# Two expert layers of a two-block model on one Trainium2 core: dense experts, or only the two that each token chose

## The chip, the cores and the metric

The kernel runs on one core of a Trainium2 chip. Its time is the device time of one execution in microseconds (us); lower is better. Everything is 32-bit float, apart from a few bf16 masks. 2048 tokens of width 128 go through four layers.

## The reference

```python
x = x + linear_attention(layernorm(x))     # layer A: 8 sequences of 256 tokens, 16 heads
x = x + experts_0(layernorm(x))            # layer B, called f below
x = x + attention_block(layernorm(x))      # layer C: softmax attention, 16 heads of 8, and an MLP 128-512-128
x = x + experts_1(layernorm(x))            # layer D, called m below
# experts_0: 8 experts and 1 shared, hidden width 176, two chosen of eight for each token
h = silu((x @ w1[e] + b1[e]) * (x @ w3[e] + b3[e]));  y[e] = h @ w2[e] + b2[e]
y = sum over the 2 chosen e of rw[t, e] * y[e]  +  shared(x)
# experts_1: 8 experts and 1 shared, hidden width 512, two chosen of eight, no biases
y[e] = gelu(x @ routed_up[e]) @ routed_down[e]
y = x + shared(x) + sum over the 2 chosen e of gates[t, e] * y[e]
```

The gates of the six experts that a token did not choose are zero, so a kernel may compute all eight experts and multiply by zero, or only the two chosen.

## The kernel before

The program is written out engine by engine: TensorE, VectorE (DVE), ScalarE (ACT), GpSimd (POOL) and the DMA queue of SyncE (SP) each run a fixed list of instructions in order, and semaphores tie them together. There is no planner; the order in the text is the order on the engine.

The first 745 us are layer A, a software pipeline over the eight sequences (`for it in range(-2, SEQS)`, three sequences in flight). Its result goes to DRAM by sequence, in the output tensor. Then `pair_layers(it, more)` runs four times, each time for a pair of sequences: 512 tokens, in four chunks of 128 (G = 4). A turn of `pair_layers` does, in this order on TensorE:

- layer B, dense. `up_tile(p, k)`, k = 0 to 13: 14 tiles of hidden units (8 experts with 128 units each, 4 tiles that hold the remaining 48 units of two experts, 2 for the shared one), each with two matmuls of 512 tokens (L1393, w1 and w3). ACT adds b3 (`gate_of_tile`, L817), DVE adds b1 and multiplies (`product_of_tile`, L2100), ACT applies Silu to two tiles (L823). Then the down products, four chunks by nine experts (L1572 and L1573 for the routed ones, L1582 to L1584 for the shared one), and DVE adds the eight outputs with their weights (L2250). For the first pair the up tiles are spread over the last two iterations of layer A.
- two normalisations and layer C: `turn_tokens`, q/k/v (L1622), rotation on DVE (L2275 to L2279), turning of q and k (L1634), scores in six units (`scores`, L1658 and L1664) each with a row maximum on DVE (`tensor_reduce`, L2287), the transposed scores with Exp on ACT (`turned_scores`, `values`, L1696, L1700, L1723, ACT L1022), the projection (L1773), the MLP (L1783, L1788).
- layer D: the router (L1545) and nine experts, `up(p, e, banks)` (four matmuls of 512 tokens, L1595), ACT Gelu (`hidden`, L984, four of 128x512), `down` (16 matmuls of 128x128, L1605), DVE `accumulate` (L2221).

So that TensorE has work while layer C waits for DVE and ACT, six of the nine m experts of a pair are put off into the next turn: expert 3 after the merge, experts 4 to 6 between the score units, 7 after the projection, 8 after the MLP (`FIRST_LATE`, `SCORE_LATE`, `PROJ_LATE`, `MLP_LATE`). The first turn has nothing to put there and calls `keep_busy`, matmuls whose result nobody reads (L1069). The last turn computes all nine at its end. All weights are in SBUF by 720 us. POOL computes the inverse roots of the normalisations (L543) and some additions, and is idle nearly all the time after layer A.

```python
def up(p, e, banks):
    for i in range(HT1):
        pe.matmul(ps[:, banks[i], :], m_up[:, e, i * P:(i + 1) * P], hT_m, ...)
def down(p, e, bank, half, chunks=range(G)):
    for c in chunks:
        for i in range(HT1):
            mm = pe.matmul(ps[:, bank, c * P:(c + 1) * P], hid1[half][:, i, c * P:(c + 1) * P], m_down[:, e, i, :], ...)
```

Of the kernel before, what the change touches and what calls it, by code (L numbers as in the profile page):

```python
# [6 lines left out]
F32 = mybir.dt.float32  # L7
BF16 = mybir.dt.bfloat16
ALU = mybir.AluOpType
# [4 lines left out]
P = 128  # L14
SEQS, SEQ = 8, 256
CH = SEQ // P
# [27 lines left out]
C_END = C_RESET + G * E  # L44
# [9 lines left out]
NORMS = ((0, G), (0, CH), (0, CH), (CH, G), (CH, G), (0, G), (0, G))  # L54
N_LN, N_HT, N_RT = len(NORMS), 4, 2
# [6 lines left out]
EXPERTS = E + 1  # L62


UP_BANKS = (0, 1, 2, 3)
FIRST_LATE, SCORE_LATE, PROJ_LATE, MLP_LATE = 3, (4, 5, 6), 7, 8
FIRST_UP, FIRST_DOWN = (0, 1, 0, 1), 6
SCORE_UP, SCORE_DOWN = (4, 5, 4, 5), (6, 7, 3)
PROJ_UP, PROJ_DOWN = (1, 2, 3, 5), 6
MLP_DOWN = 5  # L70
# [13 lines left out]
FIRST_TURN, FIRST_LOGITS = (0, 7), (2, 6)  # L84
UP_ORDER = (*range(E, E + 4), *range(E), E + 4, E + 5)
AHEAD = 1
DOWN0 = (4, 0, 2, 4)
ARENA = 44032
AT_MIX, AT_REST = 11520, 13568
AT_PAIR = AT_MIX + UP0 * P  # L90

def constants():
# [16 lines left out]
    c[:, C_RESET:] = 1  # L112
    c[:, C_RESET:C_END:E] = 0
# [19 lines left out]
def program(nc, t, out):  # L133
# [10 lines left out]
    with ExitStack() as ctx:  # L144
# [11 lines left out]
        reset = con[:, C_RESET:C_END]  # L156
# [11 lines left out]
        w3 = sb("w3", [P, UP0 * P])  # L168
        b1 = sb("b1", [P, UP0])
        b3 = sb("b3", [P, UP0])  # L170
        w2 = sb("w2", [P, E + 1, P])
        w2r = sb("w2r", [P, E + 1, P])
# [11 lines left out]
        h_tok = sb("h_tok", [P, G, P])  # L184
# [7 lines left out]
        taken = {1: 0, 2: AT_PAIR}  # L192
# [25 lines left out]
        m_up = carve(1, [E + 1, HT1 * P], at=0)  # L218
        m_down = carve(1, [E + 1, HT1, P], at=(E + 1) * HT1 * P)
        a_w = 2 * (E + 1) * HT1 * P  # L220
        a_wqkv = carve(1, [3 * P], at=a_w)
        a_wo = carve(1, [P], at=a_w + 3 * P)
        a_w1 = carve(1, [HT1 * P], at=a_w + 4 * P)
        a_w2 = carve(1, [HT1, P], at=a_w + 8 * P)
        assert a_w + 12 * P <= AT_MIX
        w_mix = carve(1, [MIX * P])
        w1 = carve(1, [UP0 * P], at=AT_MIX)
# [37 lines left out]
        logit = sb("logit", [P, G, E])  # L265
        rmax = sb("rmax", [P, G])
        rexp = sb("rexp", [P, G, E])
        rsum = sb("rsum", [P, G])
        score = sb("score", [P, G, E])
        biased = sb("biased", [P, G, E])  # L270
        top = sb("top", [P, G, 8])
        over2 = sb("over2", [P, G, E])
        is2 = sb("is2", [P, G, E])
        rank = sb("rank", [P, G, E])
        room = sb("room", [P, G])
        rw = sb("rw", [P, G, E + 1])
        gates = sb("gates", [P, G, E])
# [2136 lines left out]
```

## Time and profile before

| | |
|---|---|
| median of 3 runs | 1462.49 us (1462.07 to 1467.66) |
| profiled execution, first to last instruction (span) | 1459.5 us |
| median less that span | 3.0 us |
| TensorE busy, matmuls | 1289.2 us (88%) |
| DVE, ACT, POOL busy | 917.6, 691.8, 313.2 us |
| mean granted TensorE clock | 0.928 of full speed |
| DMA | 17.72 MB moved, mean 12 GB/s |

The profile belongs to one execution. A busy TensorE is not TensorE at its peak, since matmuls overlap; the profile shows next to each stretch the clock that TensorE was granted, as a share of 2.4 GHz (1.2 GHz is 0.5). "Idle before, releaser" is what an engine waited for ahead of an instruction. The tool's start times are from the span's start.

### The profile page before, as it was taken

The page shows a single profiled execution, that of the slowest core. Times are in us where ns is not written, and L with a number is a line of the kernel's source. Part 1 is how long each engine was busy: PE and PEld are TensorE (multiplying, and loading weights), DVE is VectorE, ACT ScalarE, POOL GpSimd, SP SyncE. Part 2 cuts the span into 40 slices and gives each one's busy share as a digit, 9 for nine tenths or more (in the row PEclk, how much of TensorE's full clock was granted, in tenths as well). Part 3 has the DMA queues.
Part 4 walks back from the last instruction along what each step waited for, and adds up shares of the span by engine and source line. Part 5 has one row for each costly group of instructions (what it writes and reads, how often), then busy time and mean ns, then how long its engine had stood idle before and what let it go on. Part 6 is the DMA issues. An engine that isn't in the chain of part 4 may idle for free.

```text
span 1459.5 us, 27412 instructions
## 1 busy us (share of the span) xinstructions
PE 1289.2 (88%) x11270; PEld 915.4 (63%) x11270; DVE 917.6 (63%) x2381; ACT 691.8 (47%) x1322; POOL 313.2 (21%) x234
## 2 busy tenths in 40 slices
PE   4778899898989899888987889898998989989898
PEld 3455667676666667676774546765666657666576
DVE  6897989999999999885446234543346323453321
ACT  3656474655557474644421435234453344534442
POOL 4241432625162342624120010000000000000100
PEclk8878889898989999887997899999999999999999
DMA  2100000000000000010400000000000000000000
GB/s 81 52 2 4 2 1 12 2 12 2 12 2 12 2 2 8 2 40 2 159 4 8 1 1 1 8 1 1 8 1 8 1 1 8 1 1 2 1 8 8
DMA packets 15068, 17.72 MB, mean 12 GB/s; under 512 B 2567, under 2 KB 13216, under 8 KB 14560
## 3 DMA queue, kind: packets, MB, share of 16 engines
q1 hardware_dynamic: 12768, 14.09, 2.9%
q8 instruction: 89, 1.46, 0.4%
q0 software_dynamic: 576, 1.76, 0.4%
q10 hardware_dynamic: 1600, 0.12, 0.1%
q14 instruction: 35, 0.29, 0.1%
HBM read 13.87 MB, written 2.10 MB: 11 GB/s over the span
## 4 chain that ended last, share of the span: by engine, by line
PE 56%; DVE 30%; ACT 6%; issue 4%; POOL 3%; DMA 1%; ACTq 0%; DVEq 0%; POOLq 0%
PE ps L1595 8%; PE ps L1605 8%; PE ps L1393 6%; DVE arena L1874 5%; DVE arena L1972 4%; DVE arena L1975 4%; ACT arena L1022 3%; PE ps L1286 2%; DVE arena L2250 2%; PE ps L1228 2%; PE ps L1299 2%; PE ps L1147 2%; PE ps L1664 2%; PE ps L1700 2%; DVE arena L1945 2%
## 5 line engine op out<-in xcount | busy, mean ns | idle before, releaser
L984 ACT ACTIVATE arena<-ps 128x512 f32<-128x512 f32 x144 | 85.2, 597 | 179.1 <-PE ps L1595 179.1
L1874 DVE SCALAR_TENSOR_TENSOR arena<-ps,conv_w,arena 128x255 f32<-128x255 f32 (+2 forms) x384 | 162.5, 475 | 9.5 <-ACT arena L686 4.9
L543 POOL TENSOR_TENSOR rstd<-var_eps,half_power 128x2 f32<-128x2 f32 (+1 forms) x28 | 23.3, 833 | 606.1 <-DVE var_eps L1845 606.1
L1605 PEld LDWEIGHTS ps<-arena 128*128 128x128 f32 x1152 | 132.6, 192 | 24.8 <-issue 9.9
L1605 PE MATMUL ps<-arena 128*128 128x128 f32 x1152 | 136.9, 277 | 7.1 <-ACT arena L984 4.1
L1595 PE MATMUL ps<-arena 128*128 128x512 f32 x288 | 132.7, 606 | 0.0
L2221 DVE SCALAR_TENSOR_TENSOR arena<-ps,gates,arena 128x128 f32<-128x128 f32 x128 | 36.0, 345 | 114.7 <-PE ps L1605 114.1
L537 POOL TENSOR_SCALAR arena<-arena 32x1024 f32<-32x1024 f32 x32 | 88.5, 2765 | 52.8 <-DVE arena L1986 50.7
L1972 DVE TENSOR_TENSOR arena<-arena 128x30 f32<-128x30 f32 (+14 forms) x240 | 94.8, 395 | 7.3
L2287 DVE TENSOR_REDUCE arena<-ps 128x8 f32<-128x2048 f32 (+1 forms) x24 | 54.8, 2292 | 63.3 <-PE ps L1664 63.3
L1975 DVE TENSOR_TENSOR arena<-arena 128x30 f32<-128x30 f32 (+14 forms) x240 | 83.9, 349 | 8.2
L524 POOL TENSOR_TENSOR o_rstd<-ssq,half_power 128x16 f32<-128x16 f32 x16 | 47.0, 2939 | 193.9 <-DVE ssq L2013 193.9
L1130 PE MATMUL ps<-arena 128*128 128x256 f32 x256 | 80.2, 448 | 9.4 <-DVE arena L1874 8.0
L1595 PEld LDWEIGHTS ps<-arena 128*128 128x128 f32 x288 | 50.9, 192 | 59.9 <-issue 44.2
L665 ACT ACTIVATE arena<-ps,log_beta 128x128 f32<-128x128 f32 x256 | 72.8, 368 | 26.5 <-PE ps L1147 26.2
L2100 DVE SCALAR_TENSOR_TENSOR arena<-ps,b,arena 128x512 f32<-128x512 f32 x56 | 41.5, 749 | 64.4 <-ACT arena L817 64.3
L508 POOL TENSOR_TENSOR arena<-con,log_decay 128x512 f32<-128x512 f32 x64 | 65.4, 1040 | 36.8 <-PE ps L1147 23.0
L1286 PE MATMUL ps<-arena 128*128 128x64 f32 x512 | 66.2, 290 | 5.8 <-DVE arena L1947 5.6
L1286 PEld LDWEIGHTS ps<-arena 128*128 128x128 f32 x512 | 64.7, 206 | 10.1 <-issue 8.5
L1147 PE MATMUL ps<-arena,con 128*128 128x512 f32 x128 | 69.9, 629 | 0.0
L1022 ACT ACTIVATE arena<-ps 128x512 f32<-128x512 f32 x96 | 49.5, 602 | 36.6 <-PE ps L1700 36.6
L686 ACT ACTIVATE arena<-ps,conv_w 128x256 f32<-128x256 f32 x128 | 51.6, 486 | 29.7 <-PE ps L1130 29.1
(250 smaller groups left out, 2857.2 us busy)
## 6 DMA issues: line engine op xcount, KB each, us to landing
arena<-in_routed_up SPq DMA_DIRECT2D x1, 2048.0 KB, 9.3
arena<-in_routed_down SPq DMA_DIRECT2D x1, 2048.0 KB, 12.9
x_ln<-in_x SPq DMA_DIRECT2D x8, 128.0 KB, 2.2
arena<-in_w_mix SPq DMA_DIRECT2D x1, 1024.0 KB, 7.3
x_in<-in_x SPq DMA_DIRECT2D x8, 128.0 KB, 2.6
out_x<-x_res SPq DMA_DIRECT2D x8, 128.0 KB, 1.9
arena<-out_x SPq DMA_DIRECT2D x4, 256.0 KB, 3.1
out_x<-arena SPq DMA_DIRECT2D x4, 256.0 KB, 2.2
```

Source lines behind the costliest of these rows:

```text
L537: pool.tensor_scalar(um[r, :, r], uc[r, :, :], -1.0, None, ALU.mult).then_inc(s["um_blocks"], 1)
L984: act.activation(hid1[half][:, i, :], ps[:, banks[i], :], ACT.Gelu).then_inc(s["mgelu"], 1)
L1022: act.activation(probsT[u % 2][:, j, :], ps[:, 4 + j, :], ACT.Exp).then_inc(s["probs_ready"], 1)
L1130: mm = pe.matmul(ps[:, PAIR_BANK[p], j * SEQ:(j + 1) * SEQ], w_mix[:, m * P:(m + 1) * P], hT3[:, f % 3, :], start=True, stop=True)
L1147: pe.matmul(ps[:, k % 2, :], beyond, gm[k % NB], start=False, stop=True, skip_group_check=True)\
L1286: mm = pe.matmul(ps[:, 5 + g, h * DH:(h + 1) * DH], um[:, VH * c + v, :], v_tok[:, c, v, :], start=True, stop=True)
L1393: mm = pe.matmul(ps[:, up_bank(p, k) + j, :], w[:, i * P:(i + 1) * P], hT0[:, :], start=True, stop=True)
L1595: pe.matmul(ps[:, banks[i], :], m_up[:, e, i * P:(i + 1) * P], hT_m, start=True, stop=True)\
L1605: mm = pe.matmul(ps[:, bank, c * P:(c + 1) * P], hid1[half][:, i, c * P:(c + 1) * P], m_down[:, e, i, :], start=(i == 0), stop=(i == HT1 - 1))
L1874: ins = dve.scalar_tensor_tensor(conv_tile(f, m)[:, sh:SEQ], ps[:, PAIR_BANK[p], j * SEQ:(j + 1) * SEQ - sh], conv_w[:, m, TAPS - 1 - sh:T ...
L1972: me.did(dve.tensor_tensor(tmp, inv[:, j + 1:BLOCK, j:j + 1].to_broadcast([P, rows, j]), inv[:, j:j + 1, 0:j].to_broadcast([P, rows, j]), ...
L1975: me.did(dve.tensor_tensor(inv[:, j + 1:BLOCK, 0:j], inv[:, j + 1:BLOCK, 0:j], tmp, ALU.subtract))
```

## The change

Both expert layers are rewritten so that only the chosen experts are computed. Layer A is untouched but for what is put between its last steps. Per expert layer and group of tokens (seven groups: f of pair 0, f of pair 1, f of pairs 2 and 3 together, m of each pair):

1. `route` as before, then TensorE `counts` (three matmuls with triangular masks) and DVE `places` (25 small instructions with waits between them) work out, for every token, the two rows of a list sorted by expert, every expert's part rounded up to 128 rows, and for every tile of 128 rows the expert that it belongs to.
2. POOL `scatter`: two indirect DMAs per chunk write the 128 token rows to their places in a DRAM list (`sent`).
3. A group of c chunks has 2c + 7 tiles, whatever the routing: 15, 15, 23 for f and 15 in each of four m groups, 113 in all. Per tile POOL `weights` gathers the weights of its expert from a table in DRAM (128 rows of 2832 bytes for f, 362 KB; of 4096 bytes for m, 524 KB) into a ring of five; SP loads the token rows in blocks of four tiles; TensorE turns them, makes four up products of 128x128 and two (f) or four (m) down products; DVE copies the turned tokens and (f) makes two products; ACT makes (f) two additions, one Silu and one copy or (m) one Gelu of 128x512 and one copy; SP stores the result rows in DRAM (`made`).
4. POOL `fetch`: two indirect gathers per chunk bring each token's two result rows back, and DVE `combine` adds them with their gates, two instructions per chunk.

The tables and the zeroed lists are written at run time by SP, at iteration 0 of layer A (`expert_tables`, about 30 DMAs in one queue, about 14 MB written). The shared experts stay dense. f of pairs 0 and 1 comes before the first attention turn, f of pairs 2 and 3 inside turn 0, m of pair i - 1 inside turn i, m of the last pair after the last turn. The calls of `keep_busy` in the four turns are gone. Norms ahead of attention of pair i + 1 move into turn i. Its core (cut):

```diff
+GROUPS = (("f", (0,)), ("f", (1,)), ("f", (2, 3)), ("m", (0,)), ("m", (1,)), ("m", (2,)), ("m", (3,)))
+TILES = tuple(2 * c + E - 1 for c in CHUNKS)
+XS_RING, XT_RING, W_RING, HID_RING = 3, 4, 5, 3
+LAG = {"f": 2, "m": 1}
+SLOTS = (
+    {"u0": (0, 2), "u1": (2, 5), "u2": (5, 8), "u3": (8, 11), "u4": (11, 14), "u5": (14, 17), "proj": (17, 20), "mlp": (20, 23)},
+    {"u2": (0, 1), "u3": (1, 3), "u4": (3, 5), "u5": (5, 7), "proj": (7, 11), "mlp": (11, 15)},
...
@@ POOL
+            def scatter(g, lo, hi):
+                kind, pairs = GROUPS[g]
+                pool.wait_ge(s["slots_ready"], g + 1)
...
+                for c in range(lo, hi):
...
+                    for slots in (slot_high, slot_low):
+                        pool.indirect_dma_start(
+                            out=sent[g], out_offset=bass.IndirectOffsetOnAxis(ap=slots[:, col:col + 1], axis=0),
...
+            def weights(g, lo, hi):
...
+                for k in range(lo, hi):
+                    j = TILE0[g] + k
+                    after(pool, "down_psum", j - W_RING + 1)
+                    pool.indirect_dma_start(
+                        out=w_ring[:, j % W_RING, 0:width], out_offset=None, in_=table,
+                        in_offset=bass.IndirectOffsetOnAxis(ap=row_of[:, j:j + 1], axis=0),
...
+            def fetch(g):
...
+                for c in range(CHUNKS[g]):
...
+                    for k, slots in enumerate((slot_high, slot_low)):
+                        pool.indirect_dma_start(
+                            out=fetched[:, c, k, :], out_offset=None, in_=made[g],
...
@@ POOL, last iteration of layer A
+                if it == SEQS - 1:
+                    scatter(0, 0, 1)
...
                     for b in range(NB):
                         weighted(i, b)
+                if it == SEQS - 1:
+                    scatter(0, 1, CHUNKS[0])
+                    weights(0, 0, W_RING)
                 if has_i:
                     root_of_squares(i, 0)
...
+            weights(0, W_RING, 10)
+            inverse_root("f", 2)
+            scatter(1, 0, CHUNKS[1])
+            weights(0, 10, 11)
+            inverse_root("f", 3)
+            weights(0, 11, TILES[0])
+            weights(1, 0, W_RING)
+            fetch(0)
...
+            weights(1, 8, TILES[1])
+            scatter(2, 0, CHUNKS[2])
+            weights(2, 0, W_RING)
+            fetch(1)
...
@@ TensorE
+            def tiles(g, lo, hi):
+                lag = LAG[GROUPS[g][0]]
+                for k in range(lo, hi):
...
+                    up_tile(g, k)
+                    if k + 2 < TILES[g]:
+                        turn_tile(g, k + 2)
+                    if k >= lag:
+                        down_tile(g, k - lag)
...
+            def turn(i):
+                turn_tokens(i, 1, 3, h_a, "a4")
...
+                    up_m(i - 1)
+                    counts(2 + i)
+                    down_m(i - 1)
+                    pe.wait_ge(s["slots_ready"], 3 + i)
                 for c in range(G):
+                    turn_qk(i, c)
                 for u in range(UNITS):
+                    scores(i, u)
...
+                    slot(f"u{u}")
...
@@ DVE, the end
+            for i in range(PAIRS):
+                turn(i)
+            places(me, LAST_GROUP)
+            add_shared(PAIRS - 1)
+            dve.wait_ge(s["shared_added"], PAIRS)
+            combine(me, LAST_GROUP - 1)
+            tiles(LAST_GROUP, 0, TILES[LAST_GROUP])
+            combine(me, LAST_GROUP)
```

On DVE a turn begins with rotation of chunks 0 and 1, `places` of the pair before, rotation of chunks 2 and 3, the addition of the shared expert and (from turn 2 on) `combine` of the pair before that, and then the row maxima.

## Rows read from the trace of the kernel before

**Rows 1.** The page, chain that ended last, by engine.

```profile
PE 56%; DVE 30%; ACT 6%; issue 4%; POOL 3%; DMA 1%; ACTq 0%; DVEq 0%; POOLq 0%
```

**Rows 2.** Stretches: length; busy of PE, PEld, DVE, ACT, POOL; clock, DMA share, GB/s.

```profile
0.00:745.40 745.40, 643.33 (x6644) 473.76 (x6645) 629.55 (x1492) 416.83 (x875) 275.86 (x195) 0.89 0.06 20
745.40:776.80 31.40, 23.62 (x181) 19.99 (x179) 16.76 (x71) 2.52 (x3) 2.78 (x4) 0.97 0.04 12
776.80:860.80 84.00, 70.66 (x607) 42.83 (x608) 31.41 (x64) 28.81 (x52) 5.78 (x5) 0.85 0.00 1
860.80:884.40 23.60, 23.60 (x132) 17.03 (x133) 7.79 (x41) 10.56 (x16) 1.02 (x1) 0.94 0.00 1
884.40:1061.20 176.80, 162.66 (x1163) 110.83 (x1162) 75.84 (x236) 73.21 (x118) 9.59 (x10) 0.98 0.01 4
...
1238.50:1392.60 154.10, 139.21 (x1031) 93.57 (x1031) 67.87 (x194) 63.20 (x102) 8.58 (x9) 0.99 0.00 1
1392.60:1459.50 66.90, 63.20 (x361) 45.78 (x360) 12.55 (x52) 22.98 (x39) 0.00 (x0) 1.00 0.03 9
```

**Rows 3.** Groups by line: busy us, mean ns of one | idle before.

```profile
L1605 PE MATMUL ps<-arena 128*128 128x128 f32 x1152 | 136.9, 277 | 7.1 <-ACT arena L984 4.1 <-DVE arena L2250 3.0
L1595 PE MATMUL ps<-arena 128*128 128x512 f32 x288 | 132.7, 606 | 0.0
...
L1393 PE MATMUL ps<-hT,arena 128*128 128x512 f32 x112 | 59.1, 610 | 0.0
...
L1572 PE MATMUL ps<-w,arena 128*128 128x128 f32 x256 | 49.6, 275 | 1.1 <-DVE arena L2100 1.1
```

**Rows 4.** Four more stretches, in the columns of rows 2.

```profile
787.00:806.00 19.00, 17.99 (x167) 11.90 (x167) 13.57 (x6) 2.06 (x5) 0.00 (x0) 0.64 0.00 1
806.00:838.00 32.00, 26.27 (x313) 14.52 (x311) 5.25 (x14) 16.43 (x31) 0.00 (x0) 0.89 0.01 2
947.00:978.00 31.00, 28.58 (x241) 18.02 (x240) 14.02 (x8) 7.96 (x14) 0.00 (x0) 1.00 0.00 1
978.00:1011.00 33.00, 28.92 (x356) 19.97 (x355) 7.52 (x23) 17.37 (x32) 0.00 (x0) 0.95 0.01 1
```

**Rows 5.** DVE in order of time: start, length; first and last step of a router, of 19.

```profile
1039.00 0.19 DVE L2054 TENSOR_REDUCE rmax<-ps 128x4 f32<-128x32 f32 x1 [1.05 <-PE ps L1545]
...
1042.33 0.19 DVE L2092 TENSOR_TENSOR gates<-score,is 128x32 f32<-128x32 f32 x1
```

**Rows 6.** Groups by line that carry the prices of DVE and ACT work.

```profile
L984 ACT ACTIVATE arena<-ps 128x512 f32<-128x512 f32 x144 | 85.2, 597 | 179.1 <-PE ps L1595 179.1
...
L2287 DVE TENSOR_REDUCE arena<-ps 128x8 f32<-128x2048 f32 (+1 forms) x24 | 54.8, 2292 | 63.3 <-PE ps L1664 63.3
...
L2221 DVE SCALAR_TENSOR_TENSOR arena<-ps,gates,arena 128x128 f32<-128x128 f32 x128 | 36.0, 345 | 114.7 <-PE ps L1605 114.1 <-DVE arena L2221 0.5
...
L1000 ACT ACTIVATE arena<-ps 128x128 f32<-128x128 f32 x16 | 4.4, 277 | 12.5 <-PE ps L1622 12.5
```

**Rows 7.** POOL in order of time: direct DMAs that it issues, and a normalisation step.

```profile
35.11 0.81 POOL L480 DMA_DIRECT2D w<-in_w  x1
...
37.51 0.56 POOL L480 DMA_DIRECT2D gate_w<-in_gate_w  x1
...
722.28 2.92 POOL L524 TENSOR_TENSOR o_rstd<-ssq,half_power 128x16 f32<-128x16 f32 x1 [15.53 <-DVE ssq L2013]
```

**Rows 8.** DVE in order of time: the same four instructions, twice.

```profile
1014.62 3.14 DVE L1851 TENSOR_SCALAR h_tok<-arena,mv,rstd 128x128 f32<-128x128 f32 x4 [1.12 <-POOL rstd L543]
...
1032.29 1.12 DVE L1851 TENSOR_SCALAR h_tok<-arena,mv,rstd 128x128 f32<-128x128 f32 x4 [1.13 <-POOL rstd L543]
```

**Rows 9.** DMA issues: KB each, us from issue to landing.

```profile
arena<-in_routed_down SPq DMA_DIRECT2D x1, 2048.0 KB, 12.9
...
out_x<-arena SPq DMA_DIRECT2D x4, 256.0 KB, 2.2
```

**Rows 10.** One stretch with the weight loads in it, in the columns of rows 2.

```profile
700.00:720.00 20.00, 20.00 (x158) 15.50 (x157) 7.71 (x12) 5.94 (x9) 2.37 (x4) 1.00 0.76 290
```

More of the change, by code:

```diff
@@ new lines, in _, with load_table @@
+            tiles(0, 6, 11)
+            turned_f(2)
+            tiles(0, 11, TILES[0])
+            turned_f(3)
+            tiles(1, 0, 2)
+            router(2)
+            tiles(1, 2, TILES[1])
+            for h in range(2):
+                gate_shared(2, h, 6 + h)
+            for h in range(2):
+                hidden_shared(2, h)
+            tables = [2]
+            def load_table(function):
+                act.wait_ge(s["act_step"], tables[0])
+                act.activation(act_pad[:, :], act_pad[:, :], function, scale=0.0).then_inc(s["act_step"], 1)
+                tables[0] += 1
@@ new lines, in turn @@
+                for k in range(HT1):
+                    act.wait_ge(s["fup_psum"], i * (HT1 + 1) + k + 1)
+                    act.activation(hid1[:, k, :], ps[:, k, :], ACT.Gelu, bias=a_b1[:, k:k + 1]).then_inc(s["fgelu"], 1)
+                slot("mlp")
+                turned(i, 3, 3)
+                router(3 + i)
+            act.wait_ge(s["w_c_in"], 16 * 12)
+            for i in range(PAIRS):
+                turn(i)
+            hidden_m(PAIRS - 1)
+            tiles(LAST_GROUP, 0, TILES[LAST_GROUP])
@@ L1816, in _ @@
+                mm.then_inc(s["fup_psum"], 1)
+                slot("mlp")
+                turn_tokens(i, 3, 3, tokens_m(i), "n6")
+                route_m(i)
+            for i in range(PAIRS):
+                turn(i)
+            up_m(PAIRS - 1)
+            counts(LAST_GROUP)
+            down_m(PAIRS - 1)
+            pe.wait_ge(s["shared_added"], PAIRS)
+            tiles(LAST_GROUP, 0, TILES[LAST_GROUP])
         @block.vector
@@ L2068, in route @@
+                if kind == "f":
+                    me.did(dve.tensor_tensor(biased[:, 0:n, :], score[:, 0:n, :], over_heads(gate_b[:, :], n), ALU.add))
                     me.settle()
-                    chosen = biased
+                    ranked = biased
                 dve.memset(pad[:, :], 0.0)
-                for c in range(G):
-                    me.did(dve.max(top[:, c, :], chosen[:, c, :]))
+                for c in range(n):
+                    me.did(dve.max(top[:, c, :], ranked[:, c, :]))
@@ new lines, in turn @@
+                if i >= 2:
+                    dve.wait_ge(s[f"sent{(1 + i) % 2}"], 16 * SENT[1 + i])
+                norm(me, "n6", i, x, tokens_m(i))
+                slot("mlp")
+                dve.wait_ge(s["h_ready"], NORM_NO["n6", i])
+                me.did(dve.tensor_tensor(x, x, tokens_m(i), ALU.add))
+                me.settle()
+                route(me, 3 + i)
+            for i in range(PAIRS):
+                turn(i)
+            places(me, LAST_GROUP)
+            add_shared(PAIRS - 1)
```

1629 lines of the change are left out of this document (944 added, 685 removed), and 2 rows, old and new, of the table SLOTS.

## The prediction

> **What bounds the kernel now.** I read the chain that ended last first [rows 1]: TensorE holds 56% of it, DVE 30%, ACT 6%, DMA 1%. That is a mean over unlike stages, so I cut the span at the landmarks of the program [rows 2]. Until 745.4 us layer A runs; the experts hardly touch it. Then come the merge of the first pair (31.4 us), its attention turn from q/k/v to router (84.0), three m experts (23.6), a full turn of 176.8 in which TensorE is busy 162.7, a second one like it (177.3, from 1061.2), the third up to its router (154.1), and the last nine m experts (66.9, TensorE busy 63.2). From 884.4 on TensorE bounds the kernel at a clock of 0.98 to 1.00, and the experts are what it does. POOL works 9.6 us in a turn of 177 and DMA is idle: these two the change will load.
>
> How much is expert work? L1595 takes 132.7 us and L1605 136.9 [rows 3]. L1393 has a twin of its size for the other weight, and L1572 too, so layer B takes about 2 x 59 + 2 x 50 = 218. In all 488 us of TensorE. Per 128 columns the rows give 132.7/288/4 = 0.115 us and 136.9/1152 = 0.119, so a 128x128 product costs as much as a quarter of a 512-wide one, and small tiles lose nothing there; I use 0.12.
>
> **What TensorE gets back.** An f tile has 7 products (one turn, four up, two down): 0.84 us; an m tile 9: 1.08. 53 f tiles make 45 us, 60 m tiles 65, shared experts about 40. So 150 instead of 488: some 340 us of 1460 leave TensorE. This is the ceiling, not the gain, because the turn without experts is a chain through DVE and ACT. The trace has that turn: the first pair has no experts to fill with, and it takes 84.0 us from q/k/v to router [rows 2], where a full turn takes 176.8. The change can hardly go below 84 per turn.
>
> **Prices of what is new.** POOL issues 64 scatters, 113 weight gathers and 64 fetches, 241 indirect DMAs. No row shows one. Direct DMAs hold POOL 0.56 us, 0.81 with 7 KB to a partition; the longest POOL instruction of this program is 2.92 [rows 7]. An indirect one has to read 128 indices and make each address, so it is above the direct one: I take 1.2 us, twice the small one, and keep 0.56 and 2.9 as ends. A weight gather moves 0.52 MB (m) or 0.36 (f). While the weights came in, DMA ran at 290 GB/s [rows 10], which gives 1.8 and 1.25 us; the slowest large load made 2 MB in 12.9 us [rows 9], which gives 3.2 and 2.3. I take the fast end. A landing adds about 2 us: 256 KB to DRAM take 2.2 [rows 9]. A load for a slot of the ring of five can start once the tile five back is finished; that is 1.2 + 1.8 + 2 = 5 us over four tiles, 1.25, for m, so the transfer's 1.8 sets an m tile; and 1.2 + 1.25 + 2 over three tiles, 1.5, for f, to which I add 0.6 because four engines hand each f tile on in turn: 2.1, an estimate.
>
> The Trainium skill, page "DMA: Bandwidth & Descriptors", section "Anatomy of one DMA — SWDGE (gpsimd) path", fits a POOL-issued DMA as 2.0 us plus its bytes over 436 GB/s; by that an m gather is 3.2 us, an estimate from the page, and an m tile nearer 1.5 us than 1.8, some 5 us less in the sum.
>
> ACT: an f tile needs two additions of 128x128 and a copy (0.28 each [rows 6]) and a Silu of 256 columns (some 0.45 between 0.277 and 0.597), 1.3 us; an m tile one Gelu (0.597) and a copy, 0.9. DVE: a copy (0.3) and, for f, two products (0.345 each): 1.0 us for f, 0.3 for m. `places` is 25 small DVE instructions. A router's 19 take 3.5 us [rows 5], so `places` takes 5 to 6, 4 until the slots are out. `route` stays at 3.5.
>
> **The sum, stretch by stretch.**
>
> 1. Layer A, 745 becomes 757. POOL gets 13 indirect DMAs (15.6 us) ahead of the root of the last sequence's first chunk; it was idle 15.5 us there [rows 7], but the scatter can only begin after `places`, so about 10 of them show, and two `places` less a router on DVE add 2. The tables: SP writes about 14 MB while SP's next DMAs (a store of a result, the next inputs) queue behind them in one ring. At 290 GB/s this is 50 us, at a quarter of that (short rows of 256 to 512 bytes, some of 4) 200. Inputs are loaded an iteration of 82 us ahead. I take nothing and keep 0 to 40.
> 2. From there to the first q/k/v, 31 becomes 58: 24 f tiles are left of the 30 of groups 0 and 1, at 2.1 us = 50; shared expert and turn, 8. DVE has 10 us of norms f, 24 of tiles, 13 of norms ahead of attention, 17 of routing: about the same 60, partly in the way. POOL has 41 DMAs = 49 us plus roots: as long.
> 3. Turn 0, 84 becomes 128. The shared expert of pair 3 stands before the turning of q and k: +8. Each of six score units holds three f tiles: row maximum 2.29 [rows 6] and three tiles of DVE work, about 5.3, plus 1.2 of score matmuls: 6.5 against the 3 us of rows 4 (19 us for six): +20. POOL still has fetch(1) ahead of the next gathers: +8. Six more tiles behind attention: +8.
> 4. Turns 1, 2 and 3, each from router to router: 108. Head, 24: transpose and q/k/v 7, shared up products with their Gelu table load 4, counts, then `places` 5.5 on DVE between two rotations, the slots wait, turning of q and k, 0.7 and 2.8 for shared addition and `combine`. Scores with seven m tiles, 25 (31 before [rows 4]). Soft maximum and values 32 to 33 as in both rows 4. Projection, MLP, normalisations with eight tiles, 26. Scatter (8 x 1.2 = 10), landing and the first gathers end about 30 us after the router, as the third unit (the first with a tile) begins: this hides, just. Then 3 x 108 = 324 instead of 23.6 + 176.8 + 177.3 + 154.1 = 531.8.
> 5. The tail, 67 becomes 72. Nothing runs beside it: router and slots 10, scatter 10, landing and loading 5, 15 tiles at 1.8 = 27, store 2, fetch 10 + 2, `combine` 3, final store 3. The dense tail that it replaces needed no round trip.
>
> 757 + 58 + 128 + 324 + 72 = 1339. TensorE now works in bursts. Its clock was 0.64 in the unfilled score stretch and 1.00 in the filled one of the next pair [rows 4], that is a mix of 1.2 and 2.4 GHz after thin work; `keep_busy` is gone. Half clock makes an m tile 2.1 us; 20 us over all turns is my estimate of what shows. 1359, and 3.0 outside the span of this one execution (median 1462.5 less span 1459.5): **1362 us**.
>
> **A port shared by DVE and POOL.** Four normalising instructions took 3.14 us while POOL worked beside them and 1.12 when it did not [rows 8]. The twelve norms in the pipeline of turns 1 to 3 and before could each lose 2 us to POOL: bounded by 0 and 24, in the 20 above. The Trainium skill says on "SBUF — State Buffer", section "Who interferes with whom", that a DVE copy or tensor_scalar of this kind takes the port pair that POOL needs to write descriptors, and each blocks the other wholly; the trace agrees on the DVE side (3.14 beside 1.12), and no run here shows the POOL side.
>
> **The rivals.**
>
> POOL's queue is the bound (slower). Place: between the scatter of group 0 and the first score unit of turn 0 POOL has 75 indirect DMAs in order, and in the tail 16 lie bare. Each 1 us more per DMA costs 13 + 62 there, some 10 in each of turns 1 to 3 (scatter on the way to the first tile), 16 in the tail and, over 1.8 us, the pace of its 15 tiles: 120 or more. At 2.0 us the gain is gone (1362 + 97 = 1459); at 2.5 it is about 1515. For it: nothing in the trace prices an indirect DMA, and the norms' roots wait in the same queue. Against it: the direct ones at 0.56. By the rule of the Trainium skill's page "SBUF — State Buffer" descriptor writing would be held up beside DVE copies in this queue; that is this rival by another cause.
>
> The clock falls (still faster). If all four turns run near the 0.64 of the thin stretch, tiles (15 x 1 us) and the attention products add about 15 us more a turn: 1362 + 60 = 1422.
>
> Better cover. A price near 0.6 and turns near the 84 us of the unfilled one (95): 39 from the turns, 10 from the tail, some from the start: 1305.
>
> The change doing less than it says is hardly one: the tile count is fixed at 113 whatever the routing, and 49 of those are rounding; it is in the sum.
>
> **How the numbers follow.** Forecast case 0.57, better cover 0.12, clock 0.10: all faster. POOL's queue 0.21, of which 0.04 falls within 0.5% (7 us, about what a measurement of this kernel can tell from no change) and 0.17 above. The range goes down to 1290, past the better case, and up to 1475, into the POOL case, since its price is the widest bound; about 0.05 and 0.13 stay outside.
>
> **What would show it.** Right: POOL's indirect DMAs at 1.0 to 1.4 us; a turn of 105 to 115 between routers with TensorE busy about 65%; the tail near 72, led by POOL and DMA; 120 to 140 for turn 0, led by DVE. Wrong: indirect DMAs of 2 us or more, TensorE waiting for w_ring in the score units, an input wait around 260 us behind the tables, layer A ending after 770, or a clock near 0.6 through the turns.

## The result, and the profile after

The change makes the kernel **slower: 1543.54 us** (1540.03 to 1545.70, 4 runs) against 1463.68 us of the kernel before on the same chip, a ratio of 1.0535 with a 95% interval of 1.0513 to 1.0558. The prediction was 1362, 1290 to 1475.

The page of the changed kernel: span, busy times, the chain that ended last (compare [rows 1]), and the groups by line that the steps spoke of.

```profile
span 1543.8 us, 28311 instructions
...
PE 1187.1 (77%) x10951; PEld 914.2 (59%) x10983; DVE 917.4 (59%) x2516; ACT 669.8 (43%) x1450; POOL 542.1 (35%) x465
...
DMA packets 89540, 99.75 MB, mean 65 GB/s; under 512 B 14983, under 2 KB 73104, under 8 KB 89280
...
PE 40%; DVE 27%; issue 17%; ACT 6%; DMA 4%; POOL 3%; SPq 0%; ACTq 0%; POOLq 0%; DVEq 0%
...
L1693 PE MATMUL ps<-arena 128*128 128x128 f32 x904 | 154.0, 325 | 45.5 <-issue 23.7
...
L1704 PE MATMUL ps<-arena 128*128 128x128 f32 x692 | 113.1, 308 | 5.7 <-ACT arena L1068 5.7
...
L1680 PE MATMUL ps<-con,arena 128*128 128x128 f32 x113 | 38.9, 344 | 97.2 <-DMA arena<-sent 40.1
...
L711 POOL DMA_INDIRECT arena<-table_m,row_of x60 | 60.2, 1003 | 107.0 <-PE ps L1704 97.1
...
arena<-sent SPq DMA_DIRECT2D x23, 256.0 KB, 5.2
made<-arena SPq DMA_DIRECT2D x23, 256.0 KB, 3.0
```

L1693 are the up products of a tile, L1704 the down products, L1680 its transposition, L711 the weight gathers, `sent` and `made` the sorted rows and their results. TensorE was freed of 102 us, not of 340, and its share of the chain fell from 56% to 40%, while "issue" and DMA took 21% in place of 5%. The span cut at the landmarks of the prediction (columns as in [rows 2]):

```profile
745.40:781.30 35.90, 25.75 (x184) 24.06 (x182) 16.70 (x56) 10.63 (x29) 11.44 (x8) 0.87 0.14 41
781.30:905.70 124.40, 67.88 (x387) 59.69 (x385) 46.54 (x192) 36.74 (x109) 57.13 (x59) 0.74 0.36 106
905.70:1056.90 151.20, 112.57 (x898) 86.14 (x900) 61.34 (x180) 60.52 (x151) 39.11 (x40) 0.86 0.27 80
1056.90:1190.30 133.40, 102.83 (x875) 78.05 (x877) 52.95 (x175) 46.34 (x90) 44.43 (x45) 0.86 0.28 87
...
1449.90:1543.80 93.90, 44.67 (x309) 40.97 (x309) 16.48 (x76) 18.16 (x37) 38.97 (x39) 0.76 0.42 132
```

Turns 2 and 3 are 129.8 us each. Against the five terms:

| stretch | forecast | measured | w1_split, below |
|---|---|---|---|
| 1 layer A ends | 757 | 781.3 | 775.8 |
| 2 to the first q/k/v | 58 | 124.4 | 106.0 |
| 3 turn 0 | 128 | 151.2 | 132.5 |
| 4 turns 1 to 3 | 324 | 393.0 | 346.9 |
| 5 tail | 72 | 93.9 | 83.6 |

No stretch is as forecast, and in none is an engine busy throughout: TensorE has 55% of stretch 2 and 77% of turn 1. What TensorE waited for over the whole span (the waits by line: us in total, times, longest):

```profile
PE ps L1680 <- DMA arena<-sent: 40.1, 11, 6.0
PE ps L1680 <- DVE arena L2472: 38.0, 16, 6.4
PE ps L1693 <- issue: 23.7, 5, 8.0
PE ps L1459 <- DVE arena L2272: 22.0, 8, 7.4
PE ps L1680 <- issue: 19.1, 1, 19.1
```

There are three kinds of wait of a tile, each for a piece of work that stood behind other work in a queue: a load of sorted rows (40.1), the copy of the last turned tile by VectorE, L2472 (38.0), and weights, put down to "issue" when the gather was late (23.7). L1459 is layer A's own, and the 19.1 is the tail's wait for its first tile. One case of the third kind, POOL in order of time (start, length, idle before in brackets):

```profile
784.77 1.05 POOL L686 TENSOR_TENSOR rstd<-var_eps,half_power 128x4 f32<-128x4 f32 x1
786.03 1.10 POOL L699 DMA_INDIRECT sent<-h_f,slot_high  x1 [0.20 <-issue]
787.43 0.99 POOL L699 DMA_INDIRECT sent<-h_f,slot_low  x1 [0.30 <-issue]
...
795.14 0.98 POOL L699 DMA_INDIRECT sent<-h_f,slot_low  x1 [0.30 <-issue]
796.43 1.05 POOL L711 DMA_INDIRECT arena<-table_f,row_of  x1 [0.30 <-issue]
805.09 1.04 POOL L686 TENSOR_TENSOR rstd<-var_eps,half_power 128x4 f32<-128x4 f32 x1 [7.61 <-DVE var_eps L2120]
806.32 1.13 POOL L711 DMA_INDIRECT arena<-table_f,row_of  x1 [0.20 <-issue]
```

and TensorE beside it:

```profile
792.64 0.61 PE L1704 MATMUL ps<-arena 128*128 128x128 f32 x4
800.25 2.04 PE L1693 MATMUL ps<-arena 128*128 128x128 f32 x8 [6.99 <-DMA arena<-table_f,row_of]
802.08 0.42 PE L1680 MATMUL ps<-con,arena 128*128 128x128 f32 x1
802.30 1.06 PE L1704 MATMUL ps<-arena 128*128 128x128 f32 x4
803.15 1.06 PE L1622 MATMUL ps<-con,h_f 128*128 128x128 f32 x4
810.33 2.04 PE L1693 MATMUL ps<-arena 128*128 128x128 f32 x8 [6.12 <-issue]
```

The gather of 796.43 stood behind eight scatters; the next one, of 806.32, behind a norm's root that itself waited for VectorE until 805.1. TensorE stood 7.0 and 6.1 us. Its next four products (eight instructions) took 2.04 us at a granted clock of 0.50, which is 1.2 GHz, where the same four take 1.06 at 1.00.

### The profile page after: what moved, and what is told of

Read it like the earlier page. It is cut to its first block, busy times and chain, and to the rows that moved or that the text cites. A ratio compares the mean times of both kernels' runs of the same rounds, so it can differ in the third digit from the quotient of the medians.

```text
span 1543.8 us, 28311 instructions
## 1 busy us (share of the span) xinstructions
PE 1187.1 (77%) x10951; PEld 914.2 (59%) x10983; DVE 917.4 (59%) x2516; ACT 669.8 (43%) x1450; POOL 542.1 (35%) x465
## 4 chain that ended last, share of the span: by engine, by line
PE 40%; DVE 27%; issue 17%; ACT 6%; DMA 4%; POOL 3%; SPq 0%; ACTq 0%; POOLq 0%; DVEq 0%
PE ps L1693 7%; PE ps L1704 4%; DVE arena L2162 4%; DVE arena L2260 4%; DMA arena<-sent 3%; DVE arena L2263 3%; PE ps L1537 2%; PE ps L1937 2%; PE ps L1479 2%; PE ps L1550 2%; PE ps L1398 2%; DVE arena L2233 1%; PE ps L1381 1%; PE ps L1680 1%; DVE arena L2235 1%
## 5 line engine op out<-in xcount | busy, mean ns | idle before, releaser
L1693 PE MATMUL ps<-arena 128*128 128x128 f32 x904 | 154.0, 325 | 45.5 <-issue 23.7
L1693 PEld LDWEIGHTS ps<-arena 128*128 128x128 f32 x904 | 139.2, 235 | 56.0 <-issue 50.8
L2472 DVE COPY arena<-ps 128x128 f32<-128x128 f32 x113 | 32.6, 289 | 179.7 <-PE ps L1680 165.7
L1704 PE MATMUL ps<-arena 128*128 128x128 f32 x692 | 113.1, 308 | 5.7 <-ACT arena L1068 5.7
L1680 PE MATMUL ps<-con,arena 128*128 128x128 f32 x113 | 38.9, 344 | 97.2 <-DMA arena<-sent 40.1
L1704 PEld LDWEIGHTS ps<-arena 128*128 128x128 f32 x692 | 102.6, 222 | 7.5 <-ACT arena L1057 4.8
L1061 ACT ACTIVATE arena<-ps 128x512 f32<-128x512 f32 x60 | 35.8, 597 | 159.4 <-PE ps L1693 159.4
L711 POOL DMA_INDIRECT arena<-table_m,row_of x60 | 60.2, 1003 | 107.0 <-PE ps L1704 97.1
L711 POOL DMA_INDIRECT arena<-table_f,row_of x53 | 54.1, 1020 | 99.9 <-PE ps L1704 92.6
L1680 PEld LDWEIGHTS ps<-con,arena 128*128 128x128 f32 x113 | 19.1, 169 | 104.9 <-issue 62.6
L1047 ACT ACTIVATE arena<-ps,arena 128x128 f32<-128x128 f32 x53 | 19.5, 367 | 126.0 <-PE ps L1693 126.0
L1068 ACT ACTIVATE arena<-ps 128x128 f32<-128x128 f32 x113 | 31.3, 277 | 93.2 <-PE ps L1704 92.0
```

The costliest lines, as they stand in the source:

```text
L711: pool.indirect_dma_start(out=w_ring[:, j % W_RING, 0:width], out_offset=None, in_=table, in_offset=bass.IndirectOffsetOnAxis(ap=row_of[:, ...
L1680: pe.transpose(ps[:, tile_banks(g, j)[1], 0:P], xs[:, b % XS_RING, k % 4, :], ident)\
L1693: mm = pe.matmul(ps[:, bank, i * P:(i + 1) * P], w[:, a:a + P], xT[:, j % XT_RING, :], start=True, stop=True)
L1704: mm = pe.matmul(ps[:, tile_banks(g, j)[2], 0:P], hid[:, j % HID_RING, i * P:(i + 1) * P], w[:, a:a + P], start=(i == 0), stop=(i == len(a ...
```

## The experiments

The theory was that waits in the engines' in-order queues cost the difference. Rivals: POOL's time and the transfers, TensorE's own time at the lower clock, and the mere number of tiles. The first four runs leave work out of the changed kernel. The edits are shown cut to their core.

**No gathers.** Every gather after the first five from each table left out: 10 of the 113 stay, 103 go (the expectation says 98).

```
+ if g not in (0, 3) or k >= W_RING: continue
- pe.wait_ge(s[f"w{j % W_RING}"], 16 * (j // W_RING + 1))
+ pe.wait_ge(s[f"w{j % W_RING}"], 16 * (1 if g < 3 else 2))
```

> Leaves out every gather of expert weights except the first five of each of the two tables: the tiles run on whatever weights lie in the ring, and the POOL queue holds 98 indirect DMAs fewer. Theory (queues): the 205 us over the forecast are waits in engines' in-order queues, and the gathers are one part of them: in the 124 us between layer A's end and the first q/k/v three waits of 6 to 8 us go, some 25 to 40 us in all, 5 to 10 us go in each turn, little in the tail: 1465 to 1500 us against 1543.5. Rival (the gathers, by POOL's time or the transfers, are what costs): 1400 us or less. Rival (each tile's own round of TensorE, VectorE and ScalarE is what costs): 1520 us or more.

1481.79 us (2 runs, 1472.61 to 1490.96), 62 less than the changed kernel: inside the theory's range. In the profile, which is that of the 1490.96, stretch 2 fell to 97.7, turns 2 and 3 to 123, the tail to 84.6. Even with ten gathers the kernel is not shown to be faster than before (ratio 1.012, 0.996 to 1.028).

**Narrow gathers.**

```
+ if g not in (0, 3) or k >= W_RING: width = 64
```

> The same 98 gathers, each of 64 columns in place of 1024 or 708: issue and queue stay, 94% of the bytes go; the tiles run on mostly old weights. Theory (queues): a wait behind other work in POOL's queue is as long as before, only the landing gets shorter (5.3 us from issue in a row of after, fetches of 64 KB took 2.5): 10 to 25 us less than 1543.5, 1518 to 1533 us. Rival (bandwidth of the transfers): as much as leaving the gathers out, within 10 us of that run.

1511.18 us (2 runs), 32 less: above the theory's 10 to 25, and about half of what leaving the gathers out gave, with 18 us between that run's two times. So bytes count for about half of the gathers' cost: 12 us in the tail (82.0), 10 in turns 1 to 3 together, 7 in turn 0 (144.3). Stretch 2 fell by 4 only, to 120.6; what holds it is mostly not the bytes.

**Light tiles.**

```
- for i, a in enumerate(at_w):        (four up products, fp32)
+ mm = pe.matmul(ps[:, bank, :]..., ident_bf, over_heads(ident_bf, AG))   (one, bf16)
- at_w = (F_W2, F_W2R) if ... else range(HT1 * P, M_ROW, P)
+ at_w = (F_W2,) if ... else (HT1 * P,)
```

> Each tile does one bf16 product of 512 columns in place of its four fp32 up products, and one down product in place of four or two: of the 154.0 and 113.1 us that these two lines were busy some 210 are left out; copies, GELUs, gathers and waits stay. Theory (queues): TensorE's work of the tiles lies beside waits of other engines, and only part of it shows: 40 to 80 us less, 1465 to 1505 us. Rival (TensorE's own time, at the low clock above all, sets the pace of the tiles): 150 us less or more, under 1395 us.

1527.66 us (2 runs), only 16 less. The two lines now had this:

```profile
L1704 PE MATMUL ps<-arena 128*128 128x128 f32 x226 | 72.9, 423 | 6.2 <-ACT arena L1068 6.0
...
L1692 PE MATMUL ps<-ident_bf 128*128 128x512 bf16 x113 | 64.1, 567 | 63.1 <-DMA arena<-table_f,row_of 25.1 <-issue 20.1 <-ACT arena L1057 14.9
```

130 us of busy time went from these two lines, not 210, because what stayed got slower: the mean clock was 0.776 against 0.853. TensorE's other products got slower too, so that its busy time as a whole fell by 68 us only, from 1187.1 to 1119.1. These 68 us bought 16. For the most part TensorE's own time does not set the pace of the changed kernel; what the lower clock took back of the gain is in the 16 and is not separated here.

**No rounding tiles.** 64 tiles in place of 113; rows sorted past them are dropped.

```
- TILES = tuple(2 * c + E - 1 for c in CHUNKS)
+ TILES = tuple(2 * c for c in CHUNKS)
```

> Leaves out the tiles that stand for rounding to whole tiles per expert: 64 tiles in place of 113 (8, 8, 16, 8, 8, 8, 8); pairs whose place lies beyond are dropped. It prices a tile. Theory (queues): some 4 us a tile in the stretch after layer A (14 tiles fewer there, -56 us), 2.5 in the tail (7 fewer, -17), about 1 to 2 in the turns (28 fewer, -30 to -50): 1420 to 1440 us. Rival (the round trips at the group changes set it, not the number of tiles): 60 us less at most, 1484 us or more.

1394.72 us (2 runs), 149 less, more than the theory's 103 to 123, and 3.0 us a tile. Stretch 2 fell by 50 for its 14 tiles (3.6 each), the tail by 24 for 7 (3.4 each). In each of turns 1 to 3 the stretch from the attention's output to the router fell from 37.4 to 27.0 for four tiles (2.6 each), while the six score units stayed at 31 with four tiles in place of seven. The number of tiles is a cost by itself, and in stretch 2 and the tail, which hold no attention, a tile costs 3.6 and 3.4 us, where 2.1 and 1.8 were forecast.

The next three move one order each, and the fourth adds dummy products; in these and all runs below the computation is complete. **Copies on ScalarE:**

```
+ act: hidden_of_tile(g, k); turned_tile(g, k + 2); made_of_tile(g, k - 1)      (m tiles)
- dve: turned_tile(g, k + 2)                                                   (m tiles)
```

> The 60 copies of a turned m tile out of PSUM go from VectorE to ScalarE, where none stands behind a norm; the same work otherwise. Theory (copies queued behind the norms): the stretch from the attention's output to the router falls from 37.4 us to about 28, what the run with 8 tiles a turn showed (27.0); 9 us in each of three turns, 25 to 30 us in all, 1514 to 1520 us. Rival (eleven tiles a turn are simply too much work for the slots): under 8 us in all.

1529.91 us (3 runs), 14 less, half of the expected. The stretch went to 33.7, 33.8 and 30.7, not to 28. TensorE in turn 1, in order of time, shows the reason:

```profile
1167.57 0.48 PE L1692 MATMUL ps<-con,arena 128*128 128x128 f32 x1 [3.06 <-DMA arena<-sent]
1167.84 1.92 PE L1716 MATMUL ps<-arena 128*128 128x128 f32 x8
1169.55 1.06 PE L1893 MATMUL ps<-con,arena 128*128 128x128 f32 x4
```

The wait for the copy was gone, and the load of the next block was late next.

**Loads first:**

```
- if k >= 1: store_block(g, k - 1)
+ if k >= 2: store_block(g, k - 2)
```

> SyncE issues the load of a block of four sorted tiles ahead of the store of two blocks before, in place of the store of one block before. Theory (queues): TensorE's waits of 4 to 8 us for a load (853.9 to 862.0, 877.9 to 882.1) go: 10 to 20 us between layer A's end and the first q/k/v, 2 to 4 us in turns and tail, 1515 to 1530 us. Rival (the weights' gathers would have held it there anyway): under 6 us.

1507.08 us (3 runs), 36 less, more than expected. Turn 0 fell from 151.2 to 130.6, and the gap ahead of the transposed scores in turns 2 and 3 from 9.0 to 3.2. Turn 1 stayed at 133.2, and the tail fell by 5.0. TensorE's waits for a load fell from 40.1 us to 5.9, and those for the copies stayed:

```profile
PE ps L1681 <- DVE arena L2473: 41.5, 17, 9.7
PE ps L1460 <- DVE arena L2273: 26.9, 8, 7.3
PE ps L1694 <- issue: 26.7, 8, 8.1
PE ps L1681 <- issue: 19.3, 1, 19.3
...
PE ps L1681 <- DMA arena<-sent: 5.9, 1, 5.9
```

The first of the two waits that the expectation named (until 862.0) had been a copy's, not a load's; stretch 2 fell by 6.5 only, and as layer A ended 7 us later in this profile, the first q/k/v came no sooner (906.2 against 905.7). The gap ahead of the transposed scores also closed in the run without gathers: load, store and weights formed one ring (a load behind a store, the store behind a tile, the tile behind its weights), and cutting it at either of two places freed it in turns 2 and 3. In turn 1 the gap stayed in y2_loads and closed without the gathers.

**POOL's order ahead of the first turn:**

```
- weights(0, W_RING, 10); inverse_root("f", 2); scatter(1, 0, CHUNKS[1])
+ weights(0, W_RING + 1, 8); scatter(1, 0, CHUNKS[1]); weights(0, 8, 10); inverse_root("f", 2)
- weights(1, W_RING, 8); (four roots); weights(1, 8, TILES[1])
+ weights(1, W_RING, 10); (two roots); weights(1, 10, 12); (two roots); weights(1, 12, TILES[1])
```

> POOL's order only, ahead of the first turn: the eight scatters of pair 1 go ahead of the gathers of tiles 8 and 9 (issued where POOL was idle, 772 to 783), tile 5's gather ahead of the last normalisation, and five gathers of group 1 ahead of the norms' roots. Theory (queues): the waits of 7.0, 8.0 and 3 us for gathers that stood behind scatters and roots go: 15 to 20 us from the 124, 1524 to 1530 us. Rival (another wait ends at the same time): under 6 us.

1530.58 us (3 runs, 1528.39 to 1546.75), 13 less, just short of the theory's range. TensorE's waits for weights put down to "issue" fell from 23.7 us to 5.4; one of 7.0, for a gather that had not landed, stayed. Layer A's last sequence took 70.5 us in place of 77.5, and stretch 2 was 5 us shorter.

**Dummy products in the waits:**

```
+ keep_busy(2, 8)      (ahead of a tile's wait for weights, groups 0, 1 and 6)
+ keep_busy(1, 14), keep_busy(1, 10)      (ahead of the norms' transpositions)
```

> Dummy bf16 products in TensorE's waits, as the kernel before had them: 8 ahead of each tile's wait for its weights from tile 7 on to the first turn and in the tail, 14 and 10 ahead of the two norms' transpositions in each turn. Rival (the clock is what costs: 0.73 in the stretch after layer A, 0.76 in the tail): the clock there goes to 0.9 or more and 25 to 50 us go, 1495 to 1518 us. Theory (queues, the clock is its effect): the products of a tile get shorter, the waits for gathers, loads and copies stay: 0 to 15 us, 1528 to 1543 us.

1594.51 us (3 runs), 51 more: neither. In the 120 us from 785 on the granted clock rose from 0.73 to 0.89, yet 175 dummy products took 45.4 us there and stretch 2 grew to 132.7; turns 1 to 3 grew by 20 us and the tail by 13. The products stand ahead of these tiles' waits whether a wait is long or short, and so can delay work that is ready. The clock's price is not measured by this, nor by x3_light, where less work and a lower clock go together. The next run says more: 71 of the 80 us lost go while the mean clock rises from 0.853 to 0.865 only (the kernel before had 0.928), so the low clock is not the main cause of the 80.

**The three orders together** (copies, loads, and POOL's order, as in the diffs above)**:**

> The three orders together: turned m tiles copied by ScalarE, SyncE's loads ahead of the store of two blocks before, POOL's order ahead of the first turn. Theory (queues): alone they gave 14, 36 and 13 us; the copies alone left TensorE waiting for a load in the middle of the stretch behind the attention (1164.5 to 1167.6), which the loads' order takes away, so that stretch falls from 37.4 to 27 or 28: 65 to 85 us together, 1460 to 1480 us. Rival (the same waits were counted more than once): under 50 us, over 1493 us.

1472.47 us (10 runs), 71 less than the changed kernel (14, 36 and 13 alone: 63). The stretch behind the attention is 29.0. The theory holds for these 71 us.

**Fetches moved:**

```
+ if i == 0: fetch(g, 0, G)      (half of group 2, ahead of the scatters; the rest behind the first gathers)
+ last turn: fetch(g) behind scatter and weights
```

> As z1_three, and POOL fetches the first half of group 2's rows ahead of the scatters of pair 0 and the second half behind the first five gathers (16 of these stood in one piece ahead of the gathers of tile 5 on in turn 1), and in the last turn the fetch of group 5 goes behind the scatters and the first gathers. Theory (queues): the gap ahead of the transposed scores in turn 1 falls from 11.6 to 3.2 us, and the tail gets 3 to 8 us shorter: 10 to 16 us under z1_three. Rival: nothing, as the same rows must be fetched by the same queue: within 4 us.

1464.04 us (10 runs), 8.4 less. The gap in turn 1 fell from 12.1 to 3.3 as expected; the tail did not get shorter (86.5 after 84.8): its first tile came 2.8 us sooner, and its 15 tiles took 39.2 in place of 34.7. The 8.4 lie between the rival's 4 and the theory's 10.

**Weights of groups 1 and 6 in an area of 15 tiles:**

```
+ if g in WIDE: return w_wide[:, j - TILE0[g], :]
```

> As z2_order, and the weights of groups 1 and 6 go to an area of 15 tiles that the attention leaves free then, so that their gathers wait for no slot of the ring of five and stand ahead of fetches and roots. Theory (a ring of five with a landing of 4 to 5 us holds the tiles at 2.5 us or more each): the tail gets 8 to 12 us shorter, the stretch between layer A and the first q/k/v 10 to 25 us: 18 to 35 us under z2_order. Rival (the round of TensorE, ScalarE and the copies holds the pace by itself): under 8 us.

1457.99 us (6 runs), 6 less, against 18 to 35: the theory that the ring of five holds the pace falls. The tail got 3 us shorter and stretch 2 got 3 us shorter; the tail's 15 tiles took 35.9 us, not less than the 34.7 that they took with the ring of five in z1_three.

**All m tiles in the score units:**

```
- "u2": (0, 1), "u3": (1, 3), "u4": (3, 5), "u5": (5, 7), "proj": (7, 11), "mlp": (11, 15)
+ "u2": (0, 3), "u3": (3, 7), "u4": (7, 11), "u5": (11, 15)
```

> As z2_order, with all 15 m tiles of turns 1 to 3 in the score units (3, 4, 4 and 4 in the last four) and none in the two norms of the stretch behind the attention. That stretch without tiles: about 20 us against 27 or 28; the units get eight tiles of 2.1 to 2.6 us more. If a tile costs the same wherever it stands: within 6 us of z2_order. Theory (the units' waits of VectorE's row maxima hide little, the norms more): 15 to 30 us more than z2_order. Rival (the tiles are hidden in the units): 10 us less or better.

1516.78 us (6 runs), 53 more than z2_order, far over the 15 to 30 expected. The units went from 30.4 to 41.9, the gap from 3.2 to about 9, and the stretch behind the attention only from 29.0 to about 26. With good order, eight tiles in the norms' waits cost 3 us there: that cover is real, and the change placed them well.

**What held stretch 2.** In z3_wide the root of norm f2 had its input at 781.7; POOL, in order of time:

```profile
782.68 0.99 POOL L718 DMA_INDIRECT sent<-h_f,slot_high  x1 [0.30 <-issue]
...
789.19 1.01 POOL L736 DMA_INDIRECT arena<-table_f,row_of  x1 [0.31 <-issue]
790.22 1.05 POOL L705 TENSOR_TENSOR rstd<-var_eps,half_power 128x4 f32<-128x4 f32 x1
```

```
- scatter(1, 0, CHUNKS[1]); weights(0, 8, 10); inverse_root("f", 2)
+ scatter(1, 0, 2); weights(0, 8, 10); inverse_root("f", 2); scatter(1, 2, CHUNKS[1])
```

> As z3_wide, but only the first four of pair 1's eight scatters go ahead of the root of norm f2; the other four behind it. There the root ran at 790.2 with its input ready at 781.7, and TensorE waited 9.7 us for a copy behind that norm. Theory (queues): 4 to 6 us less in the stretch before the first q/k/v. Rival (the next wait takes it up): within 2 us of z3_wide.

**1446.96 us** (4 runs), 11 less than z3_wide, of which 2 are the chip (the kernel before took 1461.15 on it, 1463.47 on the chip of z3_wide); a ratio to the kernel before of **0.9906** (0.9876 to 0.9936): the change in this order beats both kernels. Stretch 2 fell by 7.1; layer A's end, 4.5 us earlier in this profile, was not touched by the edit.

```
- dve: turned_tile(g, k + 2)      (f tiles too)
+ act: turned_tile(g, k + 2)
```

> As w1_split, and the copies of turned f tiles go to ScalarE too, so that only an f tile's products stand behind the norms on VectorE. Theory (copies behind norms): one more tile runs during each of the four norms ahead of the first turn, 2 to 3 us each, and one or two in turn 0: 8 to 14 us under w1_split. Rival (an f tile's products stand behind the same norm, so nothing is gained, and ScalarE, with gates, SiLU and results, gets longer): within 4 us of w1_split, or slower.

1452.82 us (4 runs, 1448.04 to 1453.83): nothing gained and 6 us lost, as the rival says: an f tile's products stand behind the same norm. In stretch 2 TensorE's waits of 16.1 us for VectorE's copies were gone, and those for ScalarE's results ahead of the up products grew from 7.8 us to 19.8, for gathers from 8.9 to 13.5.

**No tile inside layer A** (from the changed kernel): all of group 0 behind its last product, and the root of norm f2 ahead of the gathers of tile 5 on.

```
- tiles(0, 0, 2) ... tiles(0, 2, 5) ... tiles(0, 5, 6)
+ tiles(0, 0, 11)      (behind layer A's last product)
```

> From the changed kernel itself: none of group 0's tiles inside layer A, all behind its last product (and the root of norm f2 ahead of the gathers of tile 5 on). If the six tiles are what makes layer A end at 781 in place of 757: it ends at 757 to 765 and the stretch behind it gets 16 us longer, the time within 8 us of 1543.5. If the routing, places, shared expert and scatters are: it ends above 770, and the whole gets 8 us longer or more.

1552.65 us (4 runs), 9 more, and layer A ended at 770.1: both just in the second case. The six tiles are a part all the same, 11 of the 24 us over the forecast; what stays there is the other 13. The end of layer A moves by some us from profile to profile. Its last sequence alone took 66.8 us here, 77.5 in the changed kernel (70 to 82 in all 15 profiles with the tiles there) and 42.6 in the kernel before.

## Why the prediction was wrong, by its own steps

**The price of an indirect DMA was right.** POOL held 1.00 to 1.02 us for a gather (means) and 0.98 to 1.10 for a scatter, with 0.3 us between two: 1.3 us apart, where 1.2 was taken. POOL was busy 35% of the span, so the rival with POOL's queue as bound has the right sign for another reason: its threshold was 2.0 us per DMA, which was never reached. What it lacked is that a queue with time to spare can still hold a short job behind a long one.

**The landing of a gather was about right, that of a load was not.** With POOL's 1.2 us the forecast had 5 us from issue to landing for an m gather and 4.45 for an f gather (1.2 + 1.25 + 2). Measured from the same point, POOL's own 1.0 included: 5.3 and 4.1. A load of 256 KB from `sent` took 5.2, where the store of that size, the row that the 2 us came from, had 2.2 [rows 9]. The page "DMA: Bandwidth & Descriptors" of the Trainium skill, section "Anatomy of one DMA — SWDGE (gpsimd) path", gives 3.2 us for an m gather and 2.15 for a fetch of 64 KB, estimates from its fit: the trace disagrees for the first (5.3) and nearly agrees for the second (2.5). The 1.5 us that the prediction gives an m tile by that fit does not follow from it: (1.2 + 3.2) over four tiles is 1.1, an estimate too. x2_narrow puts the gathers' bytes at 32 us.

**The price of a product was misread.** "I use 0.12" comes of dividing the busy time by the count in [rows 3], but that count is of instructions, and an fp32 product is two of them: L1605's 1152 are 576 products, and the 452 up products of the tiles are L1693's 904. So a tile of 7 or 9 products (one of them a transposition) was some 1.7 to 2.2 us of TensorE at the price of those rows, not 0.84 to 1.08, and at the lower clocks it came to 306 us for 113 tiles (154.0 + 113.1 + 38.9) in place of 110. That is most of the 238 us by which the ceiling of "some 340 us" was missed. It also puts TensorE's own pace of an m tile at 1.9 us at full clock (the steady steps of the tail), over the 1.8 that the sum took from the transfer. x3_light shows that it decided little of the time of the changed kernel. It decides more once waits are gone: in w1_split TensorE is busy 26.5 of the 27 us from 1396 on, in the tail, and 98.2 of a turn's 116.0, where the prediction had 65%. No run takes products out of that kernel, so what they cost there is not measured.

**The sum assumed that work hides wherever an engine is idle; this step failed.** Stretch by stretch:

1. Layer A, 757: 781. The tables cost nothing that shows (VectorE's longest wait for an input x was 3.4 us), as taken. Of the 24, six tiles are 11 (w3_late); the division of the other 13 among routing, shared expert and scatters stays open. POOL's order took 7 us off the last sequence (y3_pool), with all six tiles in it. The step priced POOL's DMAs and `places` and put the tiles' own work there at nothing.
2. 58: 124. Shown: 14 fewer tiles take 50 away; the orders on POOL and SyncE, with the wide area for weights, give 18 of the 66. In w1_split 106 are left, with 16.1 us of waits for copies behind norms, 8.9 for gathers and 7.9 for the load of a new group. The pace of 2.1 left out that DVE's norms and POOL's roots stand in the tiles' own queues; that they are "partly in the way" was said, and not priced.
3. Turn 0, 128: 151, of which the loads' order is 20.6. This step had no load in it at all.
4. Turns, 108: 133, 130 and 130. Head 22.4 (24). Score units 31.4 (25): the error is the 25, as these took 31 in [rows 4] with the same waits for each row maximum, and four tiles in place of seven left them at 31. Gap ahead of the transposed scores 9 to 12, and 3.2 once the loads or the fetch moved. Soft maximum and values as forecast (29.6, and 3.2 of the gap). Behind the attention 37.4 (26), and 29.0 with both orders.
5. Tail, 72: 94. Slots, scatter and first weights 29.4 (25), 15 tiles 43.9 (27), store, fetch, combination and last store 20.6 (20). So the tiles are the error. They took 2.9 us each, in w1_split 2.4, both at a mean clock of 0.86, while at full clock and without a wait they follow each other at 1.9. TensorE was busy 35.4 of the 43.9 us, at times at the lower clock, and waited 6.9 for loads.

So even with all the orders the forecast is missed, by 85 us from 1362 to w1_split: stretch 1 19, stretch 2 48, turn 0 5, turns 23, tail 12, 106 together, less the 20 set aside for the clock and the port, which these stretches contain, and 1 for what lies outside the span.

**The clock** was 0.74 in stretch 2, 0.86 to 0.88 in the turns, 0.76 in the tail; the rival's 0.64 did not come. That it rises when waits go is seen in stretch 2 (0.74 to 0.82 in w1_split), not in the tail (0.76 in both). What the clock cost by itself was not isolated, so no run shows the 20 us that the sum set aside.

**The port** cost little that the trace shows. Of the 96 normalising instructions (L2125) 26 ran beside an indirect DMA: median 0.34 us, longest 0.535, against at most 0.348 for the 53 with POOL idle. Beside POOL's ordinary instructions it was otherwise, as in [rows 8]: up to 1.99 us in layer A. VectorE and POOL side by side:

```profile
867.42 0.65 DVE L2125 TENSOR_SCALAR arena<-arena,mv,rstd 128x128 f32<-128x128 f32 x2 [0.81 <-POOL rstd L686]
```

```profile
867.55 1.06 POOL L711 DMA_INDIRECT arena<-table_f,row_of  x1 [0.17 <-issue]
868.92 1.01 POOL L711 DMA_INDIRECT arena<-table_f,row_of  x1 [0.30 <-issue]
```

Both were nearly as long as alone (0.34 each for the two norms, 1.00 for the DMA). The Trainium skill's page "SBUF — State Buffer", section "Who interferes with whom", says that a VectorE instruction of this kind and POOL's writing of descriptors block each other wholly. No such block shows beside these indirect DMAs: VectorE lost 0.19 us at most and POOL 0.13.

**The signs.** Indirect DMAs of 1.0 to 1.4 us were named as a sign that the forecast holds: they came, and it did not. Of the signs against, layer A ended after 770, and TensorE waited once in the score units of turn 1 for weights (5.7 us). The signs that would have shown most of the cause, waits of a tile for its copy and for its load, were not on the list.

## What to carry to other kernels

Before work is put into the gaps of an engine, list for each of its steps the queue it joins on every engine and what stands ahead of it there; a queue busy 35% of the time can still be the one that is late. After such a change read the waits by line first: here three orders of queue entries, with the computation untouched, were worth 71 of the 80 us lost, and with three more edits (two of order, one with more room for weights) the change became 0.9% faster than the kernel before. Removing one wait shows the next (copy, then load), so test them together too.

## What the runs showed of the hardware

- An indirect DMA of 128 rows held POOL 1.0 us with 0.3 us to the next, whatever the row's length (256 bytes in x2_narrow to 4 KB). From its start to its landing it took 2.2 to 2.5 us for 64 KB, 4.1 for the f gathers and 5.3 for the m gathers, and 2.5 for these gathers cut to 64 columns.
- An fp32 product is two instructions in a profile's counts (the 452 up products of the tiles are the 904 of L1693), an fp32 transposition one (113 for 113 tiles).
- x3_light, with 113 bf16 products in place of 452 fp32 ones and 113 down products in place of 346, had a granted clock of 0.776 in place of 0.853 over the span, and of 0.55 in place of 0.74 in stretch 2. The down products that stayed took 423 ns an instruction in place of 308: part of a saving on TensorE was taken back this way.
- A VectorE instruction that takes 0.34 us alone took up to 1.99 beside an ordinary POOL instruction and at most 0.535 beside an indirect DMA.
